# Routed jobs of two sizes in a one-core decoder layer: 16 of 256 slots and 7 of 128, the small ones with rows stationary

## The chip, the cores and the metric

The kernel runs on one core of a Trainium2 chip. The time is device microseconds of one execution, and the median of three runs is given. A profile of one execution stands beside the times. Its span runs from the first to the last instruction, and the execution's own time lies a little above it.

## The reference

The input is 8 sequences of 256 tokens with 512 channels in float32, a second input of the same shape, and the weights of one decoder layer. Three blocks follow each other, each added to its input and normalised: attention with ternary weights and 16 heads, a long convolution over products of pairs of channels, and a feed-forward block with experts. The last one matters here:

```
gates  = softmax(x @ router.T)                 # 2048 tokens, 8 experts
top 2 experts of each token, their gates divided by their sum
routed = sum over the two experts of  gate * (silu(x @ wg_e) * (x @ wu_e)) @ wd_e     # wg, wu: 512 x 352, wd: 352 x 512
shared = (silu(x @ sg) * (x @ su)) @ sd                                              # hidden width 704
out    = layernorm(x + routed + shared)
```

Which expert gets how many of the 4096 token slots is known only at run time.

## The kernel before

The program is written engine by engine, with semaphores set by hand and the order of each engine's work as it stands in the code. There is no scheduler. The three blocks run one after the other. All that is told below lies in the feed-forward block.

**Jobs.** The block is a row of jobs. A job takes 256 rows (two tiles of 128 tokens) through one set of weights of hidden width 352: an expert's, or one half of the shared ones. First come 8 shared jobs on four chunks of tokens, then 23 routed jobs (`RJOBS`), then 8 shared jobs on the other four chunks. 23 jobs of 256 slots hold 4096 slots however they fall on 8 experts, since each expert's slots are rounded up to whole jobs. The router's result sets where the slots of each expert begin (`place`, lines 1674 to 1702): DVE counts the tokens of each expert, rounds up to jobs, sums up, writes a table of the expert of each job (`exp_i`) and the slot of each token (`slot_i`). GpSimd then scatters the rows of all tokens to their slots in device memory (`xg`, 32 indirect transfers, line 1453). SyncE loads the rows of a job into one of two buffers (`xrow`), and loads its weights with the expert read from the table.

**A job on TensorE** (`job`, `gate_and_up`, `down`). Each operand is held as two fp32r parts, high and low, and a product is three matmuls: high by high, low rows by high weights, high rows by low weights. The hidden width is cut into three parts f (128, 128 and 96). For each part the weights are stationary and 256 columns (the rows, turned) move: 4 pieces of the contraction, times 3, times gate and up, so 24 matmuls a part (line 1946). After the first part the rows of the next job are turned (8 transposes, line 1876). After the third part comes the down product of the job before (`down(prev)`): hidden rows stationary, 512 columns of `wd` moving, 3 parts x 2 tiles x 3 = 18 matmuls (line 1961).

**A job on ScalarE and DVE.** For each part ScalarE takes silu of gate (`sil`), DVE multiplies it by up (`hr`), ScalarE rounds that to the high part (`hh`) and DVE writes the low part (`hl`). In between ScalarE rounds the turned rows of the next job (`xh`) and DVE subtracts (`xl`); and of the weights that SyncE has loaded into one staging buffer for each matrix (`stg`), ScalarE writes the high and DVE the low part: gate of the next job after the first hidden part, up of the next job after the second, down of this job after the third. The end of DVE's low part frees the staging buffer, and SyncE, which waits for that in the order gate, up, down, store of the output, issues the next load. ScalarE copies the result of the job before to `yout`, and SyncE stores it to `yg`. When all 23 are stored, GpSimd gathers the two results of each token, beside the last 8 shared jobs.

Of the kernel before, what the change touches and what calls it, by code (L numbers as in the profile page):

```python
# [16 lines left out]
ds = bass.ds  # L17
# [7 lines left out]
def build(nc, A):  # L25
# [20 lines left out]
    RJOBS = (2 * NT * P + E * (J - 1)) // J  # L46
    VW = DH + 1
# [5 lines left out]
    xg = nc.dram_tensor("xg", (RJOBS, J, C), F32, kind="Internal").ap()  # L53
    yg = nc.dram_tensor("yg", (RJOBS, J, C), F32, kind="Internal").ap()
    xg_rows = xg.rearrange("r j c -> (r j) c")
    yg_rows = yg.rearrange("r j c -> (r j) c")
    wproj_v = A["w_proj"].rearrange("(t p) c -> p t c", p=P)

    with ExitStack() as ctx:
# [242 lines left out]
        def _(pool):  # L302
# [10 lines left out]
            for r in range(RJOBS):  # L313
                ins = nc.gpsimd.memset(job_no[:, r:r + 1], float(r))
# [585 lines left out]
        ZERO = RJOBS * J * C // (HK * P)  # L900
        assert ZERO * HK * P == RJOBS * J * C
# [37 lines left out]
        with nc.Block() as block:  # L939
            @block.sync  # L940
            def _(sp):
# [6 lines left out]
                to_clear = xg.rearrange("r j c -> (r j c)").rearrange("(h p f) -> h p f", p=P, f=ZERO)  # L948
# [225 lines left out]
        before_t = sb("before_t", [P, NT, E])  # L1174
        end_yT = mark_t + 4 * LB * B * N
# [21 lines left out]
        jobs_e = sb("jobs_e", [P, E])  # L1197
        end_e = sb("end_e", [P, E])
        base_e = sb("base_e", [P, E])
        le = sb("le", [P, RJOBS, E])  # L1200
        exp_of = sb("exp_of", [P, RJOBS])
        exp_i = sb("exp_i", [P, RJOBS], I32)
# [67 lines left out]
        with nc.Block() as block:  # L1270
            class Job:

                def __init__(self, kind, c, n, e, u, wset, wp, x, xe, xn, turns, own_d, next_gu):
                    self.kind, self.c, self.n, self.e, self.u = kind, c, n, e, u
                    self.wset, self.wp, self.turns, self.own_d, self.next_gu = wset, wp, turns, own_d, next_gu
                    self.x, self.xe, self.xn = x, xe, xn
# [11 lines left out]
            def job_r(c, e):  # L1288
                return Job("r", c, c + FIRST_R, e, 0, c + 2, e, c + XR, 1 - e, e, turns=True, own_d=True, next_gu=True)
# [7 lines left out]
            def passes(job, after):  # L1297
# [8 lines left out]
                job(job_r(0, 0), prev)  # L1306
                job(job_r(1, 1), job_r(0, 0))
# [721 lines left out]
```

## Time and profile before

| | us |
|---|---|
| median of 3 runs (lowest, highest) | 1110.16 (1109.1, 1112.19) |
| the profiled execution | 1109.7 |
| its span | 1107.9 |
| TensorE busy (matmul) | 992.4 |
| DVE busy | 771.0 |
| ScalarE busy | 483.1 |
| GpSimd busy | 311.8 |

A matmul's busy time includes the time in which it overlaps its neighbours, so the price of one in a dense row is read from start to start. In a waiting row the time in brackets is the idle time of that engine just before, with what ended it.

### The profile page before, as it was taken

How to read it: one execution, taken by the hardware profiler on the slowest of the kernel's cores; microseconds unless marked ns; L12 is line 12 of the kernel's file. 1: busy time of each engine (PE TensorE's matmuls, PEld its weight loads, DVE VectorE, ACT ScalarE, POOL GpSimd, SP SyncE). 2: the span in 40 equal slices, each digit the busy share in tenths (PEclk: the TensorE clock that was granted, in tenths of full speed). 3: DMA queues.
4: the chain of work that ended last, by engine and by line, in shares of the span. 5: the costliest groups of instructions: out<-in, count | busy, mean ns of one | idle time of the engine just before them, and what ended most of it. 6: DMA issues, size and time to landing. Idle time of an engine off the chain costs nothing.

```text
span 1107.9 us, 19853 instructions
## 1 busy us (share of the span) xinstructions
PE 992.4 (90%) x7042; PEld 865.9 (78%) x7058; DVE 771.0 (70%) x1517; ACT 483.1 (44%) x775; POOL 311.8 (28%) x469
## 2 busy tenths in 40 slices
PE   1689999999867999996689999999999999999995
PEld 1467777767646777775578989999999999999994
DVE  7667788777745899998984425666666666665766
ACT  1536566766433000001552224666655566653322
POOL 2442123233212777775420550000000000004332
PEclk9959999999888999998899999999999999999997
DMA  8323335443301444434100654677777777654433
GB/s 305 88 66 67 72 96 135 122 102 97 84 1 47 130 126 137 137 123 140 58 1 1 222 199 144 217 243 240 236 243 242 242 235 236 198 189 140 135 114 114
DMA packets 82363, 158.60 MB, mean 143 GB/s; under 512 B 7576, under 2 KB 35352, under 8 KB 82304
## 3 DMA queue, kind: packets, MB, share of 16 engines
q1 hardware_dynamic: 74880, 134.73, 39.3%
q0 software_dynamic: 7424, 23.08, 6.9%
q8 instruction: 38, 0.62, 0.2%
q14 instruction: 21, 0.17, 0.1%
HBM read 99.89 MB, written 36.78 MB: 123 GB/s over the span
## 4 chain that ended last, share of the span: by engine, by line
PE 39%; DVE 8%; POOL 3%; issue 2%; ACT 1%; DMA 1%; POOLq 0%; ACTq 0%
PE psum L1946 24%; PE psum L1961 12%; POOL xg L1453 3%; PE psum L1876 2%; DVE hl L1725 1%; DVE stats L1623 1%; DVE xs L1617 1%; DVE xl L1714 1%; PE psum L1868 1%; DVE n L1635 0%; DVE hr L1723 0%; ACT hh L1526 0%; DVE got L1752 0%; ACT xh L1495 0%; DMA xrow<-xg 0%
## 5 line engine op out<-in xcount | busy, mean ns | idle before, releaser
L1136 PE MATMUL psum<-kv,toep 128*128 128x288 f32 x640 | 155.4, 406 | 0.8 <-ACT cT L1034 0.8
L1136 PEld LDWEIGHTS psum<-kv,toep 128*128 128x128 f32 x640 | 121.5, 190 | 34.5 <-ACT cT L1034 1.0
L1462 POOL DMA_INDIRECT got<-yg,slot_i x32 | 31.8, 995 | 393.8 <-DMA yg<-yout 350.4
L1946 PE MATMUL psum<-xh,wh_g 128*128 128x256 f32 (+1 forms) x468 | 135.1, 289 | 0.8 <-issue 0.8
L1946 PE MATMUL psum<-xl,wh_g 128*128 128x256 f32 (+1 forms) x468 | 132.0, 282 | 0.0
L1946 PE MATMUL psum<-xl,wh_u 128*128 128x256 f32 (+1 forms) x468 | 131.9, 282 | 0.0
L1946 PE MATMUL psum<-xh,wl_g 128*128 128x256 f32 (+1 forms) x468 | 131.6, 281 | 0.0
L1946 PE MATMUL psum<-xh,wh_u 128*128 128x256 f32 (+1 forms) x468 | 131.5, 281 | 0.0
L1946 PE MATMUL psum<-xh,wl_u 128*128 128x256 f32 (+1 forms) x468 | 131.5, 281 | 0.0
L1526 ACT ACTIVATE hh<-hr 128x256 fp32r<-128x256 f32 (+1 forms) x117 | 49.0, 419 | 171.6 <-DVE hr L1723 171.6
L1725 DVE TENSOR_TENSOR hl<-hr,hh 128x256 fp32r<-128x256 f32 (+1 forms) x117 | 57.8, 494 | 58.4 <-ACT hh L1526 58.4
L1961 PE MATMUL psum<-wh_d,hh 128*128 128x512 f32 (+1 forms) x234 | 92.1, 394 | 0.0
L1961 PE MATMUL psum<-wh_d,hl 128*128 128x512 f32 (+1 forms) x234 | 92.0, 393 | 0.0
L1961 PE MATMUL psum<-wl_d,hh 128*128 128x512 f32 (+1 forms) x234 | 91.0, 389 | 0.0
L1522 ACT ACTIVATE sil<-psum 128x256 f32<-128x256 f32 (+1 forms) x117 | 44.1, 377 | 102.6 <-PE psum L1946 101.0
L1723 DVE TENSOR_TENSOR hr<-sil,psum 128x256 f32<-128x256 f32 (+1 forms) x117 | 48.7, 416 | 55.2 <-ACT sil L1522 55.1
L1946 PEld LDWEIGHTS psum<-xh,wh_g 128*128 128x128 f32 (+1 forms) x468 | 84.6, 181 | 2.8 <-issue 1.1
L1946 PEld LDWEIGHTS psum<-xl,wh_g 128*128 128x128 f32 (+1 forms) x468 | 84.6, 181 | 1.4
L1946 PEld LDWEIGHTS psum<-xh,wl_g 128*128 128x128 f32 (+1 forms) x468 | 84.9, 181 | 0.0
L1946 PEld LDWEIGHTS psum<-xh,wl_u 128*128 128x128 f32 (+1 forms) x468 | 84.5, 181 | 0.0
L1946 PEld LDWEIGHTS psum<-xh,wh_u 128*128 128x128 f32 (+1 forms) x468 | 84.2, 180 | 0.0
L1946 PEld LDWEIGHTS psum<-xl,wh_u 128*128 128x128 f32 (+1 forms) x468 | 83.9, 179 | 0.0
(250 smaller groups left out, 2423.6 us busy)
## 6 DMA issues: line engine op xcount, KB each, us to landing
stg_g<-in_wg SPq DMA_DIRECT2D x23, 704.0 KB, 4.5
stg_u<-in_wu SPq DMA_DIRECT2D x23, 704.0 KB, 4.4
xg<-zero SPq DMA_DIRECT2D x32, 368.0 KB, 3.9
stg_d<-in_wd SPq DMA_DIRECT2D x23, 512.0 KB, 4.0
xrow<-xg SPq DMA_DIRECT2D x23, 512.0 KB, 5.2
yg<-yout SPq DMA_DIRECT2D x23, 512.0 KB, 4.9
toep<-krow SPq DMA_DIRECT2D x32, 256.0 KB, 3.5
qst<-hi SPq DMA_DIRECT2D x48, 128.0 KB, 2.5
```

Of the source, the lines that this page charges most:

```text
L1136: ins = mm(psum[:, 4 * e + lb, :].rearrange("p (b n) -> p b n", n=YROW)[:, :, 0:PAIRN], toep[e][:, d], kv[e][:, mb * B:(mb + 1) * B, :], s ...
L1453: nc.gpsimd.indirect_dma_start(out=xg_rows, out_offset=bass.IndirectOffsetOnAxis(slot_i[:, w, t:t + 1], 0), in_=xs[:, t, :], in_offset=Non ...
L1462: nc.gpsimd.indirect_dma_start(out=got[i % 2][:, t, w, :], out_offset=None, in_=yg_rows, in_offset=bass.IndirectOffsetOnAxis(slot_i[:, w, ...
L1522: nc.scalar.activation(sil[0:w, f, :], psum[0:w, f, 0:J], ACT.Silu).then_inc(sil_ready, 1)
L1526: nc.scalar.activation(hh[j.e][0:w, f, :], hr[0:w, f, :], ACT.Copy).then_inc(hh_ready, 1)
L1617: tt(xs[:, u, :], xs[:, u, :], conv_out_bank(u), ALU.add).then_inc(res2, 1)
L1623: ins = nc.vector.bn_stats(stats2[:, u, :], xs[:, u, :])
L1723: tt(hr[0:w, f, :], sil[0:w, f, :], psum[0:w, f, J:2 * J], ALU.mult).then_inc(hr_ready, 1)
L1725: tt(hl[j.e][0:w, f, :], hr[0:w, f, :], hh[j.e][0:w, f, :].bitcast(F32), ALU.subtract).then_inc(hl_ready, 1)
L1876: ins = nc.tensor.transpose(psum[:, TR + t, k * P:(k + 1) * P], xrow[e][:, t, k * P:(k + 1) * P], ident[:])
L1946: ins = mm(psum[0:w, f, i * J:(i + 1) * J], ww[j.wp][i][:, k, f0:f0 + w], xx[j.xe][:, k, :], start=(k == 0 and ww is wh and xx is xh), sto ...
L1961: ins = mm(psum[:, DN + t, :], aa[j.e][0:w, f, t * P:(t + 1) * P], ww[j.wp][2][0:w, f, :], start=(f == 0 and aa is hh and ww is wh and (al ...
```

## The change

The 23 routed jobs become 16 of 256 slots and 7 of 128 (`BIG`, `SMALL`). They run in the order big, big, small: job c is small where c % 3 is 2, so numbers 2, 5, 8, 11, 14, 17 and 20. The two dram buffers shrink from 5888 to 4992 slots, big jobs first. A big job runs as before, with one difference: the wait for the low part of the weights is split, so that gate starts when gate's part is there and up waits for its own.

A small job has one tile of 128 rows. In it the rows are stationary and the weights move: 12 matmuls of 352 columns give gate for 128 rows (`row_half(j, 0)`), then the next job's rows are turned, 12 more give up (`row_half(j, 1)`), then comes the down product of the job before, and then the hidden rows, which now lie with tokens on the partitions, are turned by three transposes (`turn_hidden`) so that the down product can use them. ScalarE and DVE do one pass over 352 columns where they did three parts, and take the high and the low part of the hidden rows from the turned result. A small job's down product has 9 matmuls, its rows' turn 4, its load and its store half the bytes. The weights of a small job are loaded and split as those of a big one.

The placing counts blocks of 128. Each expert's blocks are paired into big jobs as far as there are 16, what is left over goes to small jobs as far as there are 7, and the rest to big jobs again; a token's slot is its rank plus a base that depends on which of the three ranges the rank falls in. The table of experts is computed behind the slots, and SyncE waits for it by a second count of `slot_ready`. The loops over routed jobs run over six jobs instead of two.

```diff
+    SMALL = E - 1
+    BIG = RJOBS - SMALL
+    SLOTS = BIG * J + SMALL * P
+    assert SLOTS >= 2 * NT * P + SMALL * P and RJOBS % 3 == 2 and SMALL == RJOBS // 3
...
+            class Routed:
+
+                def __init__(self, c0, i=None):
+                    self.c0, self.e, self.small = c0, c0 % 2, c0 % 3 == 2
+                    self.fixed = i is None
+                    self.c = c0 if i is None else 6 * i + c0
+                    at = c0 // 3 if self.small else c0 - c0 // 3
+                    self.k = at if i is None else (2 if self.small else 4) * i + at
+                    self.tiles = 1 if self.small else JT
...
             def rounds(eng, job):
-                with eng.Fori(1, RJOBS // 2) as i:
-                    for e in range(2):
-                        job(job_r(2 * i + e, e), job_r(2 * i + e - 1, 1 - e))
-                job(job_r(RJOBS - 1, 0), job_r(RJOBS - 2, 1))
+                with eng.Fori(0, RJOBS // 6) as i:
+                    for x in range(2, 8):
+                        job(job_r(x, i), job_r(x - 1, i))
+                for r in range(RJOBS // 6 * 6 + 2, RJOBS):
+                    job(job_r(r), job_r(r - 1))
...
-                sp.wait_ge(slot_ready, 1)
-                routed_gate_up(0)
-                routed_down(0)
+                sp.wait_ge(slot_ready, 2)
...
+                def small_job(j):
+                    act.wait_ge(gu_ps, NF * j.n + 1)
+                    nc.scalar.activation(row_wise(sil), psum[:, 0, 0:F], ACT.Silu).then_inc(sil_ready, NF)
+                    high_rows(j.x + 1, j.xn, j.next.tiles)
+                    high_part(j.wset + 1, 1 - j.wp, 0)
+                    high_part(j.wset + 1, 1 - j.wp, 1)
+                    high_part(j.wset, j.wp, 2)
+                    act.wait_ge(gu_ps, NF * j.n + NF)
+                    act.wait_ge(dn_ps, JT * (j.n - 1))
+                    nc.scalar.activation(hh[j.e][:, :, 0:P], psum[:, 2, 0:NF * P].rearrange("p (f n) -> p f n", n=P), ACT.Copy)\
+                      .then_inc(hh_ready, NF)
...
+                    link(tsc(blocks[:], count[:], P / 2.0 - 0.5, 1.0 / P, ALU.add, ALU.mult))
+                    whole(blocks[:])
+                    link(tsc(pairs_of[:], blocks[:], -0.5, 0.5, ALU.add, ALU.mult))
+                    whole(pairs_of[:])
+                    running(pairs_to[:], pairs_of[:])
+                    link(tsc(big_to[:, 1:E + 1], pairs_to[:], float(BIG), None, ALU.min))
+                    tsc(base_big[:], big_to[:, 0:E], float(J), None, ALU.mult)
+                    link(tt(big_of[:], big_to[:, 1:E + 1], big_to[:, 0:E], ALU.subtract))
+                    tsc(from_small[:], big_of[:], float(J), None, ALU.mult)
+                    link(stt(left[:], big_of[:], -2.0, blocks[:], ALU.mult, ALU.add))
...
                     link(tt(slots[:], before_t[:], within, ALU.add))
-                    link(tt(slots[:], slots[:], per_expert(base_e[:]), ALU.add))
+                    link(tt(base_small[:], base_small[:], base_big[:], ALU.subtract))
+                    tt(keys[:], slots[:], per_expert(from_small[:]), ALU.is_ge)
+                    tt(rest[:], slots[:], per_expert(from_more[:]), ALU.is_ge)
+                    link(tt(slots[:], slots[:], per_expert(base_big[:]), ALU.add))
+                    tt(keys[:], keys[:], per_expert(base_small[:]), ALU.mult)
+                    link(tt(rest[:], rest[:], per_expert(base_more[:]), ALU.mult))
+                    link(tt(keys[:], keys[:], rest[:], ALU.add))
+                    link(tt(slots[:], slots[:], keys[:], ALU.add))
...
                     nc.vector.tensor_copy(slot_i[:], slot_f[:]).then_inc(slot_ready, 1)
 
+                    def at_or_past(out, ends, n0, n):
+                        return tt(out, ends.unsqueeze(1).to_broadcast([P, n, E]),
+                                  job_no[:, n0:n0 + n].unsqueeze(2).to_broadcast([P, n, E]), ALU.is_le)
+                    at_or_past(le[:, 0:BIG, :], big_to[:, 1:E + 1], 0, BIG)
+                    at_or_past(le[:, BIG:RJOBS, :], small_to[:, 1:E + 1], BIG, SMALL)
...
+                    tsc(exp_i[:], exp_of[:], float(E - 1), None, ALU.min).then_inc(slot_ready, 1)
...
+                def small_job(j):
+                    low_rows(j.x + 1, j.xn, j.next.tiles)
+                    dve.wait_ge(sil_ready, NF * j.n + NF)
+                    dve.wait_ge(gu_ps, NF * j.n + 2)
+                    dve.wait_ge(hl_ready, NF * j.n)
+                    tt(row_wise(hr), row_wise(sil), psum[:, 1, 0:F], ALU.mult).then_inc(hr_ready, NF)
+                    low_part(j.wset + 1, 1 - j.wp, 0)
+                    low_part(j.wset + 1, 1 - j.wp, 1)
+                    low_part(j.wset, j.wp, 2)
+                    dve.wait_ge(hh_ready, NF * j.n + NF)
+                    tt(hl[j.e][:, :, 0:P], psum[:, 2, 0:NF * P].rearrange("p (f n) -> p f n", n=P), hh[j.e][:, :, 0:P].bitcast(F32),
+                       ALU.subtract).then_inc(hl_ready, NF)
...
                         pe.wait_ge(xl_ready, j.x + 1)
-                        pe.wait_ge(wlo_gu, 2 * j.wset + 2)
+                    if f == 2 and j.after_small:
+                        pe.wait_ge(hl_ready, NF * j.n)
                     if not (isinstance(j.n, int) and j.n == 0):
                         pe.wait_ge(hr_ready, NF * j.n + f + 1 - NF)
                     for i in range(2):
+                        if f == 0:
+                            pe.wait_ge(wlo_gu, 2 * j.wset + i + 1)
...
+                def row_half(j, i):
+                    if i == 0:
+                        pe.wait_ge(xl_ready, j.x + 1)
+                    pe.wait_ge(wlo_gu, 2 * j.wset + i + 1)
+                    pe.wait_ge(hr_ready, NF * j.n + i + 1 - NF)
+                    for k in range(KC):
+                        for xx, ww in ((xh, wh), (xl, wh), (xh, wl)):
+                            ins = mm(psum[:, i, 0:F], xx[j.xe][:, k, 0:P], ww[j.wp][i][:, k, :],
+                                     start=(k == 0 and ww is wh and xx is xh), stop=(k == KC - 1 and ww is wl))
+                    ins.then_inc(gu_ps, 1)
+
+                def turn_hidden(j):
+                    pe.wait_ge(hr_ready, NF * j.n + NF)
+                    for f, (f0, w) in enumerate(FT):
+                        ins = nc.tensor.transpose(psum[0:w, 2, f * P:(f + 1) * P], row_wise(hr)[:, f0:f0 + w], ident[:])
+                    ins.then_inc(gu_ps, 1)
...
+                        row_half(j, 0)
+                        turn_next(j)
+                        row_half(j, 1)
+                        down(prev)
+                        turn_hidden(j)
+                        return
```

On DVE, at the end of the placing, the rows from the count of each expert's tokens on stand so before (`end_e` is where an expert's jobs end, `le` and `exp_of` lead to the table of experts):

```order
L1681 TENSOR_TENSOR count<-before_t,psum 128x8
L1683 TENSOR_SCALAR jobs_e<-count 128x8
L1684 TENSOR_SCALAR jobs_e<-jobs_e 128x8
L1685 TENSOR_SCALAR jobs_e<-jobs_e 128x8
L1686 COPY end_e<-jobs_e 128x1
L1688 TENSOR_TENSOR end_e<-end_e,jobs_e 128x1 x7
L1689 TENSOR_TENSOR base_e<-end_e,jobs_e 128x8
L1691 TENSOR_TENSOR le<-end_e,job_no 128x184
L1693 TENSOR_REDUCE exp_of<-le 128x23
L1694 TENSOR_SCALAR exp_i<-exp_of 128x23
```

and so now (`blocks` are of 128 slots, `pairs` are big jobs, `big_to` where an expert's big jobs end):

```order
L1748 TENSOR_TENSOR count<-before_t,psum 128x8
L1759 TENSOR_SCALAR blocks<-count 128x8
L1751 TENSOR_SCALAR blocks<-blocks 128x8
L1752 TENSOR_SCALAR blocks<-blocks 128x8
L1761 TENSOR_SCALAR pairs_of<-blocks 128x8
L1751 TENSOR_SCALAR pairs_of<-pairs_of 128x8
L1752 TENSOR_SCALAR pairs_of<-pairs_of 128x8
L1755 TENSOR_TENSOR upto_x<-upto,pairs_of 128x64
L1756 TENSOR_REDUCE pairs_to<-upto_x 128x8
L1764 TENSOR_SCALAR big_to<-pairs_to 128x8
L1765 TENSOR_SCALAR base_big<-big_to 128x8
L1766 TENSOR_TENSOR big_of<-big_to 128x8
```

Before, the table of experts (`le` to `exp_i`) stands in the middle, and 8 more rows follow to the cast that ends the slots, 23 instructions from behind the count in all. Now 27 more follow the last row shown, 38 in all, and the 10 of the table come behind the cast.

On DVE, the first two thirds of the third routed job (number 2) before; `wl` is the low part of weights, `xl` that of the next job's rows, and ISA and REGISTER_ALU rows only set up a wait:

```order
L1723 TENSOR_TENSOR hr<-sil,psum 128x256
L1725 TENSOR_TENSOR hl_5602<-hr,hh_5600 128x256
L1711 REGISTER_ALU
L1714 TENSOR_TENSOR xl_5607<-psum,xh_5604 128x4x128 x2
L1705 ISA
L1707 TENSOR_TENSOR wl_g_5580<-stg_g,wh_g_5577 128x1408
L1720 REGISTER_ALU
L1722 REGISTER_ALU
L1723 TENSOR_TENSOR hr<-sil,psum 128x256
L1725 TENSOR_TENSOR hl_5602<-hr,hh_5600 128x256
L1705 REGISTER_ALU
L1707 TENSOR_TENSOR wl_u_5581<-stg_u,wh_u_5578 128x1408
```

and the whole of the same job, now small:

```order
L1818 TENSOR_TENSOR xl_5610<-psum,xh_5607 128x4x128 x2
L1839 ISA
L1840 REGISTER_ALU
L1842 TENSOR_TENSOR hr<-sil,psum 128x352
L1809 ISA
L1811 TENSOR_TENSOR wl_g_5580<-stg_g,wh_g_5577 128x1408
L1809 REGISTER_ALU
L1811 TENSOR_TENSOR wl_u_5581<-stg_u,wh_u_5578 128x1408
L1811 TENSOR_TENSOR wl_d_5576<-stg_d,wh_d_5573 128x1024
L1811 TENSOR_TENSOR wl_d_5576<-stg_d,wh_d_5573 96x512
L1847 TENSOR_TENSOR hl_5605<-psum,hh_5603 128x3x128
```

The low parts of gate, up and down now follow each other without hidden rows between them, the next job's rows come first, and the last row, the hidden rows' low part, stands behind all of them.

On TensorE, in the same job, the turn of the next job's rows stands between the first and the second hidden part before:

```order
L1946 MATMUL psum<-xh_5605,wh_u_5572 128x256
L1946 MATMUL psum<-xl_5608,wh_u_5572 128x256
L1946 MATMUL psum<-xh_5605,wl_u_5575 128x256
L1873 ISA
L1876 MATMUL psum<-ident,xrow_5585 128x128 x8
L1942 REGISTER_ALU
L1946 MATMUL psum<-xh_5605,wh_g_5571 128x256
L1946 MATMUL psum<-xl_5608,wh_g_5571 128x256
L1946 MATMUL psum<-xh_5605,wl_g_5574 128x256
```

and between the gate half and the up half now:

```order
L2079 MATMUL psum<-wh_g_5571,xl_5611 128x352
L2079 MATMUL psum<-wl_g_5574,xh_5608 128x352
L1992 ISA
L1995 MATMUL psum<-ident,xrow_5585 128x128 x8
L2075 REGISTER_ALU
L2076 REGISTER_ALU
L2079 MATMUL psum<-wh_u_5572,xh_5608 128x352
L2079 MATMUL psum<-wh_u_5572,xl_5611 128x352
L2079 MATMUL psum<-wl_u_5575,xh_5608 128x352
```

The operand named first is the one that moves: the rows in 256 columns before, the weights in 352 now. The same job's end, behind the down product of job 1:

```order
L2101 MATMUL psum<-wh_d_5579,hh_5604 128x512
L2101 MATMUL psum<-wh_d_5579,hl_5606 128x512
L2101 MATMUL psum<-wl_d_5582,hh_5604 128x512
L2084 REGISTER_ALU
L2086 MATMUL psum<-ident,hr 128x128 x2
L2086 MATMUL psum<-ident,hr 96x128
L2058 REGISTER_ALU
L2062 ISA
L2065 ISA
L2068 MATMUL psum<-xh_5607,wh_g_5577 128x256
```

The two transposes of 128 columns and the one of 96 are the turned hidden rows, and the last row is the first product of job 3.

## Rows read from the trace of the kernel before

**Rows 1.** The page's first part: busy time, share of the span, instructions

```profile
PE 992.4 (90%) x7042; PEld 865.9 (78%) x7058; DVE 771.0 (70%) x1517; ACT 483.1 (44%) x775; POOL 311.8 (28%) x469
```

**Rows 2.** The chain, one routed step: start us, us, engine and line

```profile
755.94 2.86 PE psum L1946 x24
758.80 0.87 PE psum L1876 x8
759.67 5.67 PE psum L1946 x48
765.34 4.13 PE psum L1961 x18
```

**Rows 3.** Windows: busy (instructions) of each engine; clock, DMA share, GB/s

```profile
662.30:676.00 13.70, 13.66 (x86) 12.93 (x87) 6.11 (x8) 5.16 (x7) 0.00 (x0) 0.88 0.51 161
676.00:960.00 284.00, 284.00 (x2059) 268.28 (x2058) 182.24 (x253) 169.18 (x251) 0.00 (x0) 1.00 0.72 228
```

**Rows 4.** The chain, at the first routed job

```profile
658.64 3.65 DMA xrow<-xg
...
663.59 7.03 PE psum L1946 x48
```

**Rows 5.** Timeline of TensorE there: start, us; idle before in brackets

```profile
662.34 1.25 PE L1876 MATMUL psum<-ident,xrow 128*128 128x128 f32 x8 [2.36 <-DMA xrow<-xg]
```

**Rows 6.** Timeline of DVE in one routed step

```profile
761.25 1.29 DVE L1714 TENSOR_TENSOR xl<-psum,xh 128x512 fp32r<-128x512 f32 x2 [0.49 <-ACT xh L1495]
...
764.05 0.41 DVE L1723 TENSOR_TENSOR hr<-sil,psum 128x256 f32<-128x256 f32 x1
...
766.22 1.63 DVE L1707 TENSOR_TENSOR wl_u<-stg_u,wh_u 128x1408 fp32r<-128x1408 f32 x1 [0.84 <-ACT wh_u L1490]
...
770.13 1.82 DVE L1707 TENSOR_TENSOR wl_d<-stg_d,wh_d 128x1024 fp32r<-128x1024 f32 x2 [1.04 <-ACT wh_d L1490]
```

**Rows 7.** Timeline of ScalarE in the same step

```profile
760.20 1.01 ACT L1495 ACTIVATE xh<-psum 128x1024 fp32r<-128x1024 f32 x1
761.11 1.37 ACT L1490 ACTIVATE wh_g<-stg_g 128x1408 fp32r<-128x1408 f32 x1
...
768.53 1.56 ACT L1490 ACTIVATE wh_d<-stg_d 128x1024 fp32r<-128x1024 f32 x2
```

**Rows 8.** Timeline of SyncE's DMA issues, the down weights

```profile
772.12 0.37 SPq L1352 DMA_DIRECT2D stg_d<-in_wd  x1
772.67 0.34 SPq L1353 DMA_DIRECT2D stg_d<-in_wd  x1
```

**Rows 9.** DMA issues from 700 to 960: KB each, median us to landing

```profile
stg_u<-in_wu SPq DMA_DIRECT2D x20, 704.0 KB, 4.4
...
stg_d<-in_wd SPq DMA_DIRECT2D x19, 192.0 KB, 4.2
```

**Rows 10.** Timeline of DVE in the placing

```profile
606.94 2.92 DVE L1680 TENSOR_TENSOR before_t<-before_t,psum 128x8 f32<-128x8 f32 x15
...
610.09 0.17 DVE L1683 TENSOR_SCALAR jobs_e<-count 128x8 f32<-128x8 f32 x1
...
615.25 0.29 DVE L1701 TENSOR_REDUCE slot_f<-keys 128x16 f32<-128x128 f32 x1
615.57 0.18 DVE L1702 CAST slot_i<-slot_f 128x32 int32<-128x32 f32 x1
615.66 0.41 DVE L1723 TENSOR_TENSOR hr<-sil,psum 128x256 f32<-128x256 f32 x1
```

**Rows 11.** Timeline of ScalarE behind the placing

```profile
621.16 0.39 ACT L1522 ACTIVATE sil<-psum 128x256 f32<-128x256 f32 x1 [2.15 <-PE psum L1946]
```

**Rows 12.** DMA issues from 615 to 665, beside the scatters

```profile
stg_u<-in_wu SPq DMA_DIRECT2D x1, 704.0 KB, 8.5
```

**Rows 13.** The page's groups: the convolution; busy, mean ns, idle before

```profile
L1136 PE MATMUL psum<-kv,toep 128*128 128x288 f32 x640 | 155.4, 406 | 0.8 <-ACT cT L1034 0.8
```

More of the change, by code:

```diff
@@ L1406, in beside @@
                     if not (fixed and r == 0):
[L1407 to L1413 removed]
+                        store(Routed(r - 1, i))
+                beside(0)
+                with sp.Fori(0, (RJOBS - 4) // 6) as i:
+                    for r in range(1, 7):
+                        beside(r, i)
+                for r in range((RJOBS - 4) // 6 * 6 + 1, RJOBS):
+                    beside(r)
                 shared_down(LAST_SET + 1, 0)
[L1415 removed]
+                store(Routed(RJOBS - 1))
                 for i, c in enumerate(FO):
@@ L1526, in gated @@
                     nc.scalar.activation(hh[j.e][0:w, f, :], hr[0:w, f, :], ACT.Copy).then_inc(hh_ready, 1)
+                def small_job(j):
[9 more added lines that the diff above has]
+                      .then_inc(hh_ready, NF)
                 def job(j, prev):
-                    for f in range(NF if j else 0):
+                    if j and j.small:
+                        small_job(j)
+                    for f in range(NF if j and not j.small else 0):
                         gated(j, f)
                         if f == 0 and j.turns:
-                            high_rows(j.x + 1, j.xn)
+                            high_rows(j.x + 1, j.xn, 1 if j.next_small else JT)
                         if f < 2 and j.next_gu:
@@ L1708, in low_part, with low_rows @@
                     ins.then_inc(wlo_gu if i < 2 else wlo_d, 1)
-                def low_rows(x, e):
+                def low_rows(x, e, tiles=JT):
                     dve.wait_ge(xh_ready, x + 1)
-                    for t in range(JT):
+                    for t in range(tiles):
                         part = slice(t * P, (t + 1) * P)
@@ L1731, in down_into_acc @@
                     ins.then_inc(down_out, 1)
+                def small_job(j):
[10 more added lines that the diff above has]
+                       ALU.subtract).then_inc(hl_ready, NF)
                 def job(j, prev):
-                    for f in range(NF if j else 0):
+                    if j and j.small:
+                        small_job(j)
+                    for f in range(NF if j and not j.small else 0):
                         hidden(j, f)
                         if f == 0 and j.turns:
-                            low_rows(j.x + 1, j.xn)
+                            low_rows(j.x + 1, j.xn, 1 if j.next_small else JT)
                         if f < 2 and j.next_gu:
@@ L1953, in down @@
                     alone = j.kind == "r"
-                    order = [(f, t) for f in range(NF) for t in range(JT)]
+                    tiles = j.c.tiles if alone else JT
+                    order = [(f, t) for f in range(NF) for t in range(tiles)]
                     if by_tile:
@@ L1964, in down @@
                         if f == NF - 1:
-                            ins.then_inc(dn_ps, 1)
+                            ins.then_inc(dn_ps, JT // tiles)
                 def job(j, prev):
+                    if j and j.small:
+                        row_half(j, 0)
[4 more added lines that the diff above has]
+                        return
                     for f in range(NF if j else 0):
```

177 lines of the change are left out of this document (109 added, 68 removed).

## The prediction

> **What bounds the kernel now.** I read the page's head first, then the chain that ended last, then a step of it engine by engine. TensorE is busy 992.4 of 1107.9 us [rows 1], and the chain through the routed jobs is nothing but its products: one routed job takes 2.86 (24 products), 0.87 (8 transposes for the next job), 5.67 (48 products) and 4.13 us (18 down products of the job before), together 13.53, and begins again at once [rows 2]. From 676 to 960 us TensorE is busy all 284.00 us at the full granted clock, while the DMA engines are 72% busy at 228 GB/s [rows 3]. So in this stretch a us of TensorE work is a us of the kernel, as long as the others keep up. Ahead of it stands another limit: the 32 scatters, the load of the first rows (3.65 us), and TensorE idle 2.36 us until they land, at 662.34 [rows 4, 5]. What lengthens the placing of the slots lengthens the kernel.
>
> **What a small job takes off TensorE.** Prices from start to start: 118.8 ns for 256 columns (8.53/72), 229.4 ns for 512 (4.13/18), 109 ns for a transpose (0.87/8) [rows 2]. Seven of 23 jobs become small (numbers 2, 5, ... 20). In one of them 72 products of 256 columns become 24 of 352. No row has 352 columns. The line through the two widths is 0.432 ns per column, so 160 ns; bounds are the two rows themselves, 119 and 229. I take 160, since both operands are of the same kind (fp32r) as in both rows. Gate and up: 24 x 0.160 = 3.84 for 8.53, so -4.69. Turning its rows: 4 transposes for 8, -0.44. Its down: 9 for 18, 2.06 for 4.13, -2.06. Added: 3 transposes of the hidden rows, +0.33. Sum -6.86, times seven -48.0. With 119 ns it is -54.9 (24 x 0.041 x 7 = 6.9 more), with 229 ns -36.4 (11.6 less).
>
> The Trainium skill (TensorE: Matmul & The Clock Gate, section "Back-to-back issue gap") gives N/2.4 + 2.5 ns between warm products, 109 and 216 ns for 256 and 512 columns; this trace does not agree, it has 118.8 and 229.4. By that rule 352 columns would be 149 ns and the kernel some 1.8 us faster than my sum; the measurement decides.
>
> **Do the other engines keep up?** The three steps of a cycle are now S (small), A (the big job behind it) and B (the next big one). On TensorE S is 1.92 + 0.87 + 1.92 + 4.13 + 0.33 = 9.17, A is 8.53 + 0.87 + 2.06 = 11.46, B is 8.53 + 0.44 + 4.13 = 13.10: 33.73 for 40.59. Weights are still split and loaded once for each job, in one staging buffer per matrix, so this work comes 20% faster.
>
> In S, DVE has the low rows 1.29, the low parts 1.63 (gate and up alike) and 1.82, and two passes over the hidden rows of about 0.5 each (an estimate: 0.41 for 256 columns, here 352 and 384) [rows 6], 7.4 in all; ScalarE 1.37 twice and 1.56 for the high parts, 1.01 for the rows, as much for the output of the same shape, and two passes, 7.3 [rows 7]. Both are under 9.17.
>
> The order matters more than the sums. In a big step the low part of "up" ends at 766.22 + 1.63, 11.91 after the step's start at 755.94 [rows 2, 6], behind a ladder that hangs on the turn of the rows. Before, TensorE asks for it at the next step's start, 13.53: 1.6 to spare. After A it asks at 11.46 + 1.42, since the change puts the wait for "up" behind the 12 products of "gate" (1.42): 12.88, 1.0 to spare. If the wait stood where it was, A would stall 0.45.
>
> Loads: SyncE issues the next load as soon as the low part has freed the buffer (772.12 for 770.13 + 1.82), and the "up" weights land in 4.4 us [rows 6, 8, 9]. In B that buffer is free 1.2 before S begins, so they land 3.4 into S; ScalarE wants them after 1.92 + 0.87 + 1.01 + 1.37 = 5.2. Spare 1.8. "Gate" is further ahead. The down weights of S go out behind B's last low part, which ends 16.0 after B's start (770.13 + 1.82), 2.9 into S; the second of their two transfers, issued 0.55 behind the first, lands in 4.2 [rows 8, 9], about 7.8 into S; ScalarE gets there at 6.5 and waits 1.3. Then 1.56 and 1.82 bring the low part to 11.2, and the hidden rows' low part to 11.7. TensorE asks for that before the third part of A, 9.17 + 2.86 + 0.87 + 2.84 = 15.7. Spare 4.0, so this stall costs nothing. A cycle moves 9.1 MB where it moved 9.6 (three sets of weights of 704 KB a matrix, and rows in and out), but in 33.73 us: 270 GB/s for 237, an estimate from the sizes. I cost keeping up at nothing; what it costs when the cover is gone is the first rival.
>
> **What the placing adds.** Before, 23 instructions stand between the count and the end of the slots, from 610.09 to the cast at 615.57, 5.48 us [rows 10]. Now there are 38. Of the 28 that wait for their predecessor, 14 are 8 wide at 0.195 (15 in 2.92) = 2.73, nine 128 wide at 0.32 (615.25 to 615.57) = 2.88, four 64 wide, not in the trace, at 0.26 between the two = 1.04, and the cast. Ten do not wait; the row that does not wait starts 0.09 behind the cast, 32 wide (615.57, 615.66), so seven at 0.09 and three 128 wide at 0.2, between 0.09 and 0.32: 1.23. Sum 7.9, and 0.4 for three memsets and one comparison ahead: +2.8, which the scatters, the row load and so TensorE take over whole. Bounds: all 38 at 0.09 is -1.7, all at 0.32 and nothing beside is +7.1. I keep +2.8, since each kind has a row near it.
>
> The table of experts now comes behind the slots, 10 instructions, about 1.9 us (half at 0.2, two at 0.34, the rest beside). SyncE's first weight loads start that much later, but they are wanted 45 us on. On DVE the hidden rows of the fourth shared step wait behind it: 615.66 becomes 620.4 [rows 10]. TensorE wants that bank when the next step starts, 2.86 before ScalarE sees its first part at 621.16, so 618.3 [rows 11]; it stalls 2.5 us until 620.8. This is absorbed: at the first routed rows TensorE has 2.36 idle and gets 2.8 more. Even if the stall drops the clock, as it dropped at the idle before 662 (granted 0.88 up to 676; 48 products in 7.03 for 5.67 and 8 transposes in 1.25 for 0.87, 1.7 us [rows 2 to 5]), 2.5 + 1.7 is under 5.2. That slow stretch at 662 I leave as it is: between 0 and 1.7 could come back if the clock stays up.
>
> Sum against the profiled execution's 1109.7: -48.0 + 2.8 = 1064.5. The median of the runs, 1110.16, is 0.5 above it: 1065.
>
> **Rivals.** (1) *The staging ring sets the pace.* For it: one buffer a matrix, only 1.0 us of spare in A, and the one "up" load that shared the engines with the scatters landed in 8.5 us for 4.4 [rows 12]. Against: at 72% busy the landings keep to 4.4. If every landing took 4.1 us longer, the down weights would reach ScalarE 11.9 into S, and DVE would be through with S at 15.8 (1.56, 1.82 and 0.5 on), where A's first hidden rows want it at 12.5 (9.17 + 2.86 + 0.5). A's ladder would be 3.3 late for 1.0 of spare: 2.3 a cycle, 16 us over seven, 1081. The Trainium skill (TensorE: Matmul & The Clock Gate, section "HAM oscillation — how this bites in real kernels") says that a TensorE that waits for a transfer in every round starts every round at the low clock. The trace agrees for one idle of 2.36 us, behind which the granted clock is 0.88 from 662.3 to 676 us, a part of it at the lower of its two levels (1.2 GHz) [rows 3]. On rows alone, were each of seven stalls followed by the 1.7 us that the stretch at 662 cost, this rival would give 1093.
>
> (2) *A wide product costs its whole bank*, or the weight side slows it: 24 x 0.229, 1077. For it: nothing but that the width is new. Against: 256 and 512 lie on a line that leaves only 8 ns at zero width.
>
> (3) *Slower than before.* The row-wise product runs at the rate of plain float32. The convolution's products of 288 columns are such: 155.4 us for 320 products (two records each), 0.486 each, 1.69 ns a column [rows 13]. Then 352 columns take 0.594, gate and up 14.3 for 8.53, a small job 5.7 - 2.2 = 3.6 us more than a big one, 7 x 3.6 + 2.8 = +28: 1138. It decides from 0.427 us a product on, where 45.2/168 is used up. Against: both sides are the same fp32r tiles that run at 0.43 ns a column in the other role.
>
> (4) *No change*: TensorE's freed time comes back as waits, because ScalarE and DVE need 13.5 us a job whatever its size. Their sums of 7.3 and 7.4 in S speak against it. 1110.
>
> **Chances.** The forecast 75%, with its own range 1058 to 1071; rival 1 12% (1071 to 1093); rival 2 6%; rival 3 3%; rival 4 1%; a gain over the forecast's own (narrower products, a placing that costs little) 3%. The range, from the bounds: down 6.9 and 1.7, to 1056; up 11.6 for the product or as much for the ring, and some of the placing, to 1080. 0.3% (3.3 us) is about what can be told from no change. Faster 0.94, same 0.02, slower 0.04.
>
> **What would show it.** In the chain, a cycle of 33.7 us with steps of 9.2, 11.5 and 13.1; 24 products of 352 columns in 3.84; from the count to the cast 7.9 us; the first routed transposes at about 665.1; no TensorE idle from there to the tail. Idle before a product that names DVE's "up" part would be rival 1; a row half of 2.7 us rival 2; one of 7 us rival 3.

## The result, and the profile after

The changed kernel takes 1063.47 us (median of 4 runs, 1061.71 to 1068.71) where the kernel before, run beside it, takes 1111.18 (4 runs): a ratio of 0.9575, 95% interval 0.9531 to 0.9619. Forecast: 1065, range 1056 to 1080. The profiled execution took 1061.71 with a span of 1059.8, for 1109.7 and 1107.9 before: 48.1 us of span.

The page's first part, which answers to [rows 1]:

```profile
PE 943.3 (89%) x6636; PEld 818.7 (77%) x6652; DVE 759.3 (72%) x1511; ACT 465.6 (44%) x747; POOL 312.4 (29%) x469
```

TensorE lost 49.1 us of busy time, and the span 48.1: its share is nearly the same, and what it lost the span lost. Here is one whole cycle in the chain (start us, us, engine and line), for [rows 2]:

```profile
768.78 1.91 PE psum L2079 x12
770.70 0.87 PE psum L1995 x8
771.57 1.92 PE psum L2079 x12
773.49 4.13 PE psum L2101 x18
777.61 0.33 PE psum L2086 x3
777.94 2.84 PE psum L2068 x24
780.78 0.87 PE psum L1995 x8
781.66 5.68 PE psum L2068 x48
787.34 2.08 PE psum L2101 x9
789.42 2.85 PE psum L2068 x24
792.27 0.44 PE psum L1995 x4
792.71 5.68 PE psum L2068 x48
798.39 4.13 PE psum L2101 x18
802.52 0.48 PE psum L2079 x3
```

From 768.78 to 802.52 it is 33.74 us, in steps of 9.16, 11.48 and 13.10. The two row halves (L2079) take 1.91 and 1.92 for 12 products of 352 columns each, 159.6 ns a product. The last row opens the next cycle at once: there is no wait in the chain. The window of the routed jobs (us; busy of TensorE, its weight loads, DVE, ScalarE and POOL; granted clock, DMA share, GB/s), for the second row of [rows 3]:

```profile
676.00:927.00 251.00, 251.00 (x1763) 236.63 (x1762) 174.72 (x229) 159.85 (x234) 0.00 (x0) 1.00 0.81 256
```

TensorE still fills every us at the full clock (2.4 GHz), while the DMA engines rose from 0.72 to 0.81 and from 228 to 256 GB/s. The loads took longer to land, as the DMA issues of 700 to 920 us show (KB each, median us from issue to landing), for [rows 9]:

```profile
stg_g<-in_wg SPq DMA_DIRECT2D x19, 704.0 KB, 5.6
stg_u<-in_wu SPq DMA_DIRECT2D x19, 704.0 KB, 5.8
...
stg_d<-in_wd SPq DMA_DIRECT2D x20, 192.0 KB, 4.4
```

The "up" weights land in 5.8 us for 4.4, the down weights in 4.4 for 4.2. The spare time of the prediction (1.8 for "up") just covers this: from 700 to 920 us ScalarE waits twice for "up", at most 0.3 us, never for "gate", and in each small job for the down weights, 12.7 us in seven. One of these waits in the timeline of ScalarE, for [rows 7]:

```profile
743.11 1.58 ACT L1539 ACTIVATE wh_d<-stg_d 128x1024 fp32r<-128x1024 f32 x2 [1.68 <-DMA stg_d<-in_wd]
```

TensorE waits for none of this. DVE's low part of "up" in a big step behind a small one (it begins at 744.20), for [rows 6]:

```profile
754.46 1.63 DVE L1811 TENSOR_TENSOR wl_u<-stg_u,wh_u 128x1408 fp32r<-128x1408 f32 x1 [0.84 <-ACT wh_u L1539]
```

Last, ahead of the routed jobs, the waits of TensorE from 590 to 665 us (line, what it waited for: us, times, longest):

```profile
PE psum L2068 <- issue: 2.7, 1, 2.7
PE psum L1995 <- DMA xrow<-xg: 0.4, 1, 0.4
```

Before there was one wait, 2.36 us for the first rows [rows 5]. Now TensorE stands 2.7 us in the fourth shared job instead, and finds the rows almost landed. The timeline of DVE in the placing, for [rows 10]:

```profile
609.13 0.17 DVE L1759 TENSOR_SCALAR blocks<-count 128x8 f32<-128x8 f32 x1
...
617.12 0.18 DVE L1792 CAST slot_i<-slot_f 128x32 int32<-128x32 f32 x1
...
619.27 0.18 DVE L1806 TENSOR_SCALAR exp_i<-exp_of 128x23 int32<-128x23 f32 x1
619.36 0.41 DVE L1827 TENSOR_TENSOR hr<-sil,psum 128x256 f32<-128x256 f32 x1
```

From the first step after the count to the cast it is now 617.12 - 609.13 = 7.99 us, 5.48 before. The hidden rows of the shared job come only at 619.36, behind the table of experts, and TensorE, which wants their bank, starts again at 619.88. The clock falls behind that stall (windows as above):

```profile
618.00:622.00 4.00, 2.12 (x13) 2.15 (x14) 2.90 (x12) 1.37 (x4) 3.08 (x4) 0.85 0.48 137
622.00:626.00 4.00, 4.00 (x28) 4.00 (x27) 1.24 (x4) 1.22 (x3) 3.09 (x4) 0.72 0.89 288
```

A granted clock between 0.50 and 1.00 is a mean over stretches at 1.2 and at 2.4 GHz. At the first routed rows, where it fell before, it now stays up (the chain, for [rows 4, 5]):

```profile
663.76 1.09 PE psum L1995 x8
664.85 5.68 PE psum L2068 x48
```

The 48 products that follow are all done at full clock, 5.68 us where it was 7.03.

**The ledger.** From the first transposes of a routed job to the first of the last stage (before 662.34 to 975.33, after 663.76 to 927.23) it is 312.99 and 263.47 us: -49.52. Of this the seven small jobs are 7 x (40.59 - 33.74) = -48.0, and the clock at the start -1.5 (1.09 + 5.68 for 1.25 + 7.03). The start of the stretch is 1.42 later: +2.5 from the count to the cast and +0.2 ahead of the count, while the work before the placing happened to run 1.1 earlier (the sums of the shared job, the last thing ahead of it on DVE, start at 604.50 for 605.61), and the way from the cast to the first transposes was 0.1 shorter (46.6 for 46.8). Behind the stretch it is 132.57 us in both.

### The profile page after: what moved, and what is told of

Read it like the earlier page. It is cut to its first block, busy times and chain, and to the rows that moved or that the text cites. A ratio compares the mean times of both kernels' runs of the same rounds, so it can differ in the third digit from the quotient of the medians.

```text
span 1059.8 us, 18908 instructions
## 1 busy us (share of the span) xinstructions
PE 943.3 (89%) x6636; PEld 818.7 (77%) x6652; DVE 759.3 (72%) x1511; ACT 465.6 (44%) x747; POOL 312.4 (29%) x469
## 4 chain that ended last, share of the span: by engine, by line
PE 36%; DVE 8%; POOL 3%; issue 2%; ACT 1%; DMA 1%; POOLq 0%; ACTq 0%
PE psum L2068 19%; PE psum L2101 11%; POOL xg L1502 3%; PE psum L2079 3%; PE psum L1995 2%; DVE hl L1829 1%; DVE stats L1687 1%; DVE xs L1681 1%; DVE xl L1818 1%; PE psum L1987 1%; DVE n L1699 0%; DVE hr L1827 0%; ACT hh L1575 0%; DVE got L1871 0%; ACT xh L1544 0%
## 5 line engine op out<-in xcount | busy, mean ns | idle before, releaser
L2068 PE MATMUL psum<-xh,wh_g 128*128 128x256 f32 (+1 forms) x384 | 111.1, 289 | 3.5 <-issue 3.5
L2068 PE MATMUL psum<-xl,wh_u 128*128 128x256 f32 (+1 forms) x384 | 108.7, 283 | 0.0
L2068 PE MATMUL psum<-xh,wh_u 128*128 128x256 f32 (+1 forms) x384 | 108.4, 282 | 0.0
L2068 PE MATMUL psum<-xl,wh_g 128*128 128x256 f32 (+1 forms) x384 | 108.3, 282 | 0.0
L2068 PE MATMUL psum<-xh,wl_u 128*128 128x256 f32 (+1 forms) x384 | 108.2, 282 | 0.0
L2068 PE MATMUL psum<-xh,wl_g 128*128 128x256 f32 (+1 forms) x384 | 107.8, 281 | 0.0
L570 DVE TENSOR_REDUCE cx<-psum 128x3 f32<-128x384 f32 x128 | 66.2, 554 | 22.3 <-PE psum L762 20.4
L2068 PEld LDWEIGHTS psum<-xh,wh_g 128*128 128x128 f32 (+1 forms) x384 | 69.1, 180 | 5.2 <-issue 4.2
L2068 PEld LDWEIGHTS psum<-xl,wh_g 128*128 128x128 f32 (+1 forms) x384 | 69.1, 180 | 0.8
L458 ACT ACTIVATE pt<-psum 128x768 f32<-128x768 f32 x64 | 51.5, 805 | 40.9 <-PE psum L801 40.1
```

The lines of the kernel that those rows point to most:

```text
L458: nc.scalar.activation(pt[:, p % 2], psum[:, s:s + 2, 0:N + P], ACT.Exp, scale=SCALE).then_inc(exp_done, 1)
L570: ins = nc.vector.tensor_reduce(cx[:, :, h], psum[:, 7 - h % 2, 0:N + P].rearrange("p (a n) -> p a n", n=P), X, ALU.max)
L2068: ins = mm(psum[0:w, f, i * J:(i + 1) * J], ww[j.wp][i][:, k, f0:f0 + w], xx[j.xe][:, k, :], start=(k == 0 and ww is wh and xx is xh), sto ...
```

## The experiments

The work ahead of the placing takes a different time in each execution: in the profiled runs (but that of the last experiment, which moves them) the last sums ahead of it start on DVE between 604.50 and 610.54 us, in two runs of the unaltered changed kernel at 604.50 and 607.67. So beside the times I compare the routed stretch of the profiled runs, from the first transposes of a routed job to the first 72 products in one piece behind the last routed job, the same stretch in each: 274.16 us in the changed kernel (663.76 to 937.92), 323.68 before (662.34 to 986.02).

**Small jobs the old way round.** The small jobs keep their 128 slots but have the weights stationary and the rows moving, as the big ones do:

```
-  self.small = kind == "r" and is_small(c)
+  self.small = False
+  self.cols = P if kind == "r" and is_small(c) else J
-  ins = mm(psum[0:w, f, i * J:(i + 1) * J], ww..., xx[j.xe][:, k, :], ...
+  ins = mm(psum[0:w, f, i * J:i * J + j.cols], ww..., xx[j.xe][:, k, 0:j.cols], ...
```

> A small job keeps the weights stationary and moves 128 rows, in 72 products of 128 columns, without the transposes of the hidden rows. Theory: a product cannot start closer than the 109 ns at which the 128-column transposes stand, so gate and up take 72 x 0.109 = 7.85 us for the 3.84 + 0.33 of the row-wise form: +3.7 us a small job, +26 us over the changed kernel, about 1089; only 3.2 of the 6.86 us a small job remain. Rival (a product costs its columns alone, 0.432 ns each and 8 ns): 64 ns, 4.6 us, +0.4 a job, about +3 us. Second rival (128 moving columns of fp32r run at a lower rate): more than 0.2 us a product, slower than the kernel before.

Measured: 1084.56 us (4 runs; 7 of before), ratio 0.9764, interval 0.9742 to 0.9786; routed stretch 296.78. The chain of one small job, as far as its gate and up:

```profile
701.48 2.63 PE psum L2069 x24
704.11 0.89 PE psum L1996 x8
705.00 4.67 PE psum L2069 x48
```

The cycle is 36.97 us (it begins again at 738.45), 3.23 more than 33.74, seven times 22.6: the whole difference of the stretches. The gate and up products of a small job cost 2.63 + 4.67 = 7.30 against 3.83 with the rows stationary. In these products half the slots in the old role thus save little, 7.30 for 8.53: halving the moving columns from 256 to 128 brings a product from 118.5 (8.53/72) to 109.6 ns (2.63/24), not to half. With 96 stationary columns, in the last third, it is 85 ns (4.67 - 2.63 = 2.04 for 24). So at 128 moving columns the price fell with the stationary columns. I had 109 ns for all 72, 24 x 0.024 x 7 = 4.0 us too much. Both rivals fall: no product came near 64 ns, and none took 0.2 us.

**The wait for "up" not split.** TensorE waits for both low parts before its first gate product:

```
+  pe.wait_ge(wlo_gu, 2 * j.wset + 2)
   ...
-      pe.wait_ge(wlo_gu, 2 * j.wset + i + 1)
```

> A big job waits for both low parts before its gate products, as in the kernel before; all else is the changed kernel. Theory: the low part of up ends 11.89 us after the start of the big step behind a small job, and that step takes 11.48 on TensorE, so the next step starts 0.4 to 0.5 us late, seven times, each stall naming DVE's up part: +3 us over the changed kernel (a step of 12.0 in place of 11.48). Rival (the staging has room, the split of the wait is worth nothing): no stall, the same time.

Measured: 1067.9 us (6 runs), ratio 0.9606, interval 0.9585 to 0.9627, which overlaps that of the changed kernel; the stretch is clearer, 279.65, 5.49 more (expected: 3). TensorE's waits from 665 to 960 us:

```profile
PE psum L2067 <- DVE wl_u L1811: 3.3, 6, 0.6
...
PE psum L2067 <- issue: 0.4, 1, 0.4
```

Seven stalls, one in each cycle (one of them under "issue"), behind the big job that follows the small one, as the ladder of A said. The cycle is 34.55 us, 0.81 more, where the waits show 0.55. The timeline of TensorE at one of them shows the rest:

```profile
796.80 0.39 PE L2100 MATMUL psum<-wl_d,hh 96*128 96x512 f32 x1
797.74 0.38 PE L2067 MATMUL psum<-xh,wh_g 128*128 128x256 f32 x1 [0.55 <-DVE wl_u L1811]
797.96 0.28 PE L2067 MATMUL psum<-xl,wh_g 128*128 128x256 f32 x1
```

A product's recorded time runs past the start of the next. From start to start it is 797.74 - 796.80 = 0.94 across the stall, where 0.23 is usual, and the first product behind it takes 0.22 where 0.12 is usual: 0.71 + 0.10 = 0.81. So a stall that breaks the row of products cost about a quarter us more than its idle time, which is most of what the expected 3 us lacked. By the stretch the split wait is worth 5.5 us.

**Small jobs in a row, and the control.** Jobs 8 to 14 are the small ones, instead of every third. This needs the loop over six jobs written out, so the control has that alone:

```
-  self.c0, self.e, self.small = c0, c0 % 2, c0 % 3 == 2
+  self.c0, self.e, self.small = c0, c0 % 2, 8 <= c0 < 15
...
-  with eng.Fori(0, RJOBS // 6) as i:
-      for x in range(2, 8):
-          job(job_r(x, i), job_r(x - 1, i))
-  for r in range(RJOBS // 6 * 6 + 2, RJOBS):
+  for r in range(2, RJOBS):
       job(job_r(r), job_r(r - 1))
```

> The seven small jobs stand in a row (jobs 8 to 14) and the loops over routed jobs are written out. Theory: a small step of 6.66 us on TensorE between two others has no cover for the staging ring of one buffer a matrix: issue and landing of 4.5 to 5.8, 1.37 on ScalarE and 1.62 on DVE are 7.6 to 8.9 us a job, so the steps between the small jobs become about 8: +6 to +13 us, about 1072, with TensorE idle before the gate half or the down product and DVE named. Rival (the ring has room, only TensorE's work counts): the same time as the changed kernel.

> The changed kernel with the loops over routed jobs written out, as a control for the kernel with the small jobs in a row. Expected by every theory: a cycle of 33.7 us and the same time within 0.3%.

The control: 1065.5 us in one run, stretch 274.16 (667.29 to 941.45), to the hundredth that of the changed kernel. In a row: 1080.23 us (4 runs), ratio 0.9726, interval 0.9700 to 0.9752; stretch 288.06, 13.9 more. The waits of TensorE from 600 to 960 us (the 2.7 is the shared job's), and then the timelines of SyncE's issues of the down weights and of ScalarE in one small job of the row:

```profile
PE psum L2094 <- DVE hl L1840: 5.9, 5, 1.8
PE psum L2061 <- issue: 2.7, 1, 2.7
PE psum L2072 <- issue: 1.4, 3, 1.0
...
```

```profile
806.74 0.34 SPq L1397 DMA_DIRECT2D stg_d<-in_wd  x1
...
814.99 0.37 SPq L1396 DMA_DIRECT2D stg_d<-in_wd  x1
815.54 0.34 SPq L1397 DMA_DIRECT2D stg_d<-in_wd  x1
```

```profile
807.13 1.38 ACT L1532 ACTIVATE wh_g<-stg_g 128x1408 fp32r<-128x1408 f32 x1 [1.28 <-DMA stg_g<-in_wg]
809.02 1.38 ACT L1532 ACTIVATE wh_u<-stg_u 128x1408 fp32r<-128x1408 f32 x1 [0.51 <-DMA stg_u<-in_wu]
811.39 1.58 ACT L1532 ACTIVATE wh_d<-stg_d 128x1024 fp32r<-128x1024 f32 x2 [0.98 <-DMA stg_d<-in_wd]
```

A small job in a row would need 1.92 + 0.44 + 1.92 + 2.06 + 0.33 = 6.67 us of TensorE, but here the ring of the down weights takes 8.80, from 806.74 to 815.54: the second of the two transfers is with ScalarE 4.65 after its issue, at 811.39; the high part and, behind it on DVE, the low part are through 3.6 later, 814.99, where SyncE issues the next two, the second 0.55 behind. The round after it takes longer, since the landing takes 5.85 (ScalarE begins at 821.39). ScalarE waits for all three matrices in a round, and TensorE's down products for the hidden rows' low part, which stands behind the down weights on DVE. This is the mechanism of rival 1 of the prediction, here brought about by the order of the jobs. I had reckoned the ring of "gate" and "up", which have one transfer each, and so expected less than came.

The stretch is 13.9 us longer, but the stalls sum to 8.9 (5.9, 1.4 and three single ones of 0.5 to 0.6). The window behind the longest stall shows a part of the rest (columns as above):

```profile
826.00:828.00 2.00, 2.00 (x7) 1.51 (x6) 1.22 (x2) 1.48 (x2) 0.00 (x0) 0.50 0.83 176
```

TensorE stood 1.84 us up to 825.44, and then the granted clock is 0.50, so 1.2 GHz, and 9 down products take 3.88 us for 2.08: 1.8 more. The eleven stalls, each at the quarter us that a broken row cost in the kernel without the split, would be another 2.9 (an estimate), which leaves 0.3.

**The placing alone.** The kernel before, with 12 linked operations of 8 columns put into its placing, which change nothing in the numbers:

```
+  for _ in range(12):
+      link(tsc(jobs_e[:], jobs_e[:], 1.0, None, ALU.mult))
```

> The kernel before with twelve more 8-wide DVE instructions ahead of the slots, each waiting for the one before: 12 x 0.2 = 2.4 us more in the placing, and nothing else of the change. Theory: the whole of it comes onto the path through the scatters: first routed transposes 2.4 us later, TensorE idle before them 2.4 + 2.4 less what TensorE itself is late, the routed jobs unchanged at 13.53, +2.4 us in all. DVE's hidden rows of the fourth shared step wait 2.4 us longer, TensorE wants them 2.2 us after the old time, so TensorE stalls hardly there and the clock falls at the first routed rows as before. Rival (the scatters or TensorE's shared jobs absorb it): first routed transposes at the old distance.

One run, 1112.17 us (before: 1111.2). The 12 took 2.44 us on DVE, and the way from the first memset to the cast grew from 8.73 to 11.21. The waits of TensorE from 600 to 990 us:

```profile
PE psum L1878 <- DMA xrow<-xg: 3.8, 1, 3.8
PE psum L1948 <- DVE hr L1725: 0.4, 1, 0.4
```

TensorE takes the delay as idle, 3.8 for 2.36, and the clock falls further behind it: 8 transposes and 48 products take 1.97 + 7.27 for 1.25 + 7.03. The stretch is 324.65, 0.97 longer. From the cast to the first transposes it is 46.4 us here, 46.6 in the changed kernel and 46.8 before: 32 scatters, the last landing and the load of the first rows, whatever the placing does. So the placing passes on, all but 0.4 of 2.5. Against the profiled execution of the kernel before (1109.7) the total is 2.5 longer, which these distances make up (2.1 and 0.97, less 0.5 by which the sums ahead of the placing started earlier); against the one run beside it (1111.2) it is only 1.0. Single runs differ too much for the total to carry this, so the case rests on the distances.

**The table of experts behind the shared job.** The changed kernel with one thing moved: the table is made after the hidden rows of the fourth shared job, so that TensorE need not wait for them:

```
+  def table():
   ...
-  passes(job, after={2: place})
+  passes(job, after={2: place, 3: table})
```

> The changed kernel with the table of experts computed behind the hidden rows of the fourth shared job instead of ahead of them. Theory: the scatters still set the first routed rows, so these come at the same time; TensorE's stall of 2.7 us in the shared jobs shrinks to about 0.6, its idle time before the first rows grows by as much, from 0.4 to about 2.4, and the clock falls there, in the routed jobs, as it did in the kernel before: the first job takes up to 1.5 us longer, the total is 0 to 1.5 us more. Rival (what DVE does first is lost for all): the first rows come 2 us sooner and the total falls by 2.

One run, 1067.63 us; stretch 277.13, 3.0 more than the changed kernel. Its waits from 600 to 960 us:

```profile
PE psum L1997 <- DMA xrow<-xg: 4.2, 1, 4.2
PE psum L2070 <- issue: 0.6, 1, 0.6
PE psum L2070 <- DVE wl_u L1813: 0.4, 1, 0.4
```

The stall in the shared job shrinks from 2.7 to 0.6, and its time comes back at the first rows, 4.2 idle for 0.4 (2.4 was expected; not counted was that the products behind the old stall now run at granted clock 1.00, from 620 to 625 us). The first rows come no sooner, 63.1 us behind the end of the choosing (603.57 to 666.68) for 63.0 (600.78 to 663.76). The clock now falls there (1.97 + 7.07 for 1.09 + 5.68, +2.3); the other 0.7 of the 3.0 is the last wait shown, 0.4 at 931.43, at the end of the stretch, with the quarter us that a broken row cost above. So the stall of 2.7 us costs nothing where it is; removed, it does harm, mainly because the same idle time then stands directly ahead of the routed products.

**The placing earlier.** The one idea for a faster version: the counts run ahead of the down products of the third shared job, and DVE places the slots between pieces of that job:

```
+  if j and j.kind == "m" and j.n == 2:
+      hidden(j, 0)
+      place_counts()
+      hidden(j, 1)
+      hidden(j, 2)
+      place_slots()
+      down_into_acc(prev)
+      table()
+      return
-  passes(job, after={2: place})
+  passes(job, after={})
...
+  if j and j.kind == "m" and j.n == 2:
+      prefix()
   if prev:
       down(prev, by_tile=j is None)
```

> The changed kernel with one thing moved: in the third shared job TensorE runs the counting product (the prefix over the choices) before the down products, and VectorE counts and places the slots before the third scaling of the hidden rows, between pieces of that job, instead of behind it. My theory: the slots are then ready about 4 us sooner against the end of the choosing; the 2.7 us that TensorE stands still at the fourth shared job and the slow-clock stretch behind it go, and the first routed rows come about 3.5 us earlier on TensorE's own clock: about 0.996 of the changed kernel, 1059.5 us. Rival 1: the scatters and the table bound the first routed job, not the placing: then the first rows gain nothing, TensorE stands still before them instead, and the time is that of the changed kernel within 0.1%. Rival 2: the down products, now behind the counting product, make a stall of their own of 1 to 2 us, and the gain is under 2 us.

> The changed kernel once more, unaltered, on the same chip as the one with the placing moved: 0.957 of the kernel before, 1063 to 1065 us, with one stall of 2.7 us of TensorE in the fourth shared job and the granted clock below 1.00 behind it. Every theory expects the same of it; it is the measure for the other.

Measured, on one chip: 1065.13 us (5 runs), ratio 0.9579, interval 0.9559 to 0.9598; the changed kernel again 1062.46 (5 runs), ratio 0.9559, interval 0.9542 to 0.9577. My theory fell: no gain, by the medians rather a loss of 2.7, which the intervals do not tell from none. The one wait of TensorE in it from 600 to 960 us is of 4.1 us, and the chain from 596 to 640 us shows that it stands one job later, behind the 72 products of the fourth shared job:

```profile
607.83 8.52 PE psum L2082 x72
616.35 4.10 issue
620.46 5.98 PE psum L2115 x18
```

It is a stall of down products as in rival 2, but larger than put (1 to 2 us) and with another cause: the down products of the third job's step, behind the counting product, did not wait. The timeline of DVE shows what those of the fourth job's step waited for:

```profile
618.98 0.18 DVE L1795 CAST slot_i<-slot_f 128x32 int32<-128x32 f32 x1
619.08 1.28 DVE L1839 TENSOR_TENSOR acc<-xs,psum 128x512 f32<-128x512 f32 x2
```

They write the banks that DVE adds from at 619.08 (the program has them wait for it, `down_out`), and this add now stands behind the placing; TensorE starts at 620.46, at first at the lower clock (granted clock 0.72 from 620 to 626 us, 5.98 us for 4.13). And the gain was mis-sized: from the end of the choosing, where DVE takes up the next hidden rows, to the cast it is 15.1 us (603.84 to 618.98) for 16.4 (603.94 to 620.31), 1.2 saved, not 4, since the pieces of the shared job that I moved between stay on the way. TensorE reaches the first rows with no idle, at 668.14, 64.3 us behind the choosing; in the changed kernel of that chip it is 62.9 (666.88). No version here is shown to beat the changed kernel.

## Why the prediction was right

- **TensorE bounds the stretch, so its time is the kernel's.** Shown: the term of -48.0 measured -48.0 (cycle 33.74 for the forecast 33.73), in which the wide product, the one price without a row, is 159.6 ns for 160. So the line through 256 and 512 columns holds between them. Rivals 2 and 3 fall with the row halves of 1.91, rivals 1 and 4 with TensorE's waits: there is none behind the first routed rows to the end of the span. The first experiment splits the term: 7 x (40.59 - 36.97) = 25.3 us come with jobs of half the slots in the old role, 7 x 3.23 = 22.6 with the change of roles. Two slips of the prediction's arithmetic changed nothing: 8.53/72 is 118.5 ns and not 118.8, with which the line still gives 160, and the price at which rival 3 would cost time is 0.160 + 45.2/168 = 0.429 us and not 0.427.
- **The product's price by the Trainium skill** (TensorE: Matmul & The Clock Gate, section "Back-to-back issue gap"): 149 ns for 352 columns, by the formula that the section gives for isolated products; this trace does not agree, it has 159.6.
- **The others keep up.** Shown, with the spare about as worked out. In A the low part of "up" ends 754.46 + 1.63 in a step that begins at 744.20, 11.89 after it (forecast 11.91), 1.0 before it is asked for. ScalarE waits for the down weights in S as said, 1.8 in the mean of seven (12.7/7) for 1.3. What was too small are the landings of "gate" and "up": I left them at 4.4, and they took 5.6 and 5.8; the spare of 1.8 covered it but for two waits of ScalarE of up to 0.3. The ring's danger was real: with the small jobs side by side it sets the pace.
- **The placing, +2.8.** 7.99 us for the forecast 7.9; it was passed on, as the 46.4 to 46.8 us from the cast to the first rows show, the same in every profiled run but that of the last experiment, where TensorE itself was late (49.2). Ahead of the count it was 0.2 for the forecast 0.4: +2.7 in all.
- **The stall of 2.5 us, absorbed.** It was 2.7, at the place named, and cost nothing. With it the slow clock moved from the routed products to the shared ones, where there was idle time to pay for it: -1.5, near the end of "0 to 1.7" that I had left out of the sum. That, and the first rows 1.4 later instead of 2.8 (the front of this execution ran 1.1 earlier), is why the profiled run is at 1061.71 and not at the sum of 1064.5: 1064.5 - 1.5 - 1.4 = 1061.6. The 1.1 is chance, and nothing that the change does.

## What to carry to other kernels

Where TensorE fills a stretch without a gap, count its products by their measured start-to-start time, and for a new shape between two measured ones take the line. Then walk every other engine and each one-buffer ring through the new, shorter step in its program order: sums per engine said little here, while one order of the small jobs kept up and another lost 14 us. A stall upstream of a wait that is there anyway was free here, and removing it cost time, so see where its time would go before removing it.

## What was not expected of the hardware

- A product with 128 moving columns took 109.6 ns with 128 stationary columns and 85 with 96, in fp32r; with 128 stationary it rose to only 118.5 at 256 moving. Halving the moving columns there bought 9 ns.
- Idle of 1.84 us between products was followed by a granted clock of 0.50 (826 to 828 us); idle of 1.67 later in the same run (up to 844.31), of 0.55 once a cycle, or of 0.4, was followed by 1.00.
- With the traffic of the stretch up from 228 to 256 GB/s the median landing of the 704 KB of "up" went from 4.4 to 5.8 us. That the traffic is the cause was not tried apart.
